# A gated delta-rule layer with an FP4 feed-forward: rows load first, weights quantised in parts, small matmuls in five pieces, a new order on every engine

### What is the reference?

```python
# x: 8 sequences, 1024 steps, 256 wide; 16 heads of 16
x = x + attn(layernorm(x)); x = x + ffn(layernorm(x))
# attn: q, k normalised per head; alpha, beta = sigmoid(x @ W + b)
def step(S, inp):
    Sk = einsum('bhij,bhj->bhi', S, k_t)
    S = a * (S - b * Sk[..., :, None] * k_t[..., None, :]) + b * v_t[..., :, None] * k_t[..., None, :]
    return S, einsum('bhij,bhj->bhi', S, q_t)
# ffn: rows and weights on an FP4 grid, a scale for every 16 values
gate = fp4_linear(x, w_gate); y = fp4_linear(x, w_up)      # 256 -> 704
return fp4_linear(silu(gate) * y, w_down)                  # 704 -> 256
```

### What does the change do?

- Loads: the projection weights, six of eleven tiles of the gate and up weights and the first rows are asked for first; the rest of the weights after. The quantisation of weights is cut into parts (gate and up in two, down in one) whose steps stand between the steps of the first chunks; so are their transposes.
- The first turns are written out (`head()`); from n = 4 on each engine follows a new `turn(n)`. Many stages work on another chunk relative to n, and several PSUM banks change hands (for example the Gram products move from ps_qk to ps_c1, the update from ps_c1 to ps_qk).
- The two halves of read, Gram, solve, attend and update are joined; attend and update stand next to each other.
- The bias is added on VectorE (`biased`) instead of by a matmul; the decays are spread by one matmul instead of two.
- `whole_a`, `whole_c` and `state_decayed` move from GpSimd to VectorE, `h_out` from VectorE to GpSimd, `lanes_even` from VectorE to ScalarE. The products of the inverse lie so that the sums read neighbouring elements.
- `turn_o` waits for the output row, not for the state; `read` waits for the state.

```diff
             def products(m, w):
-            return prod[:, m * w ** 3:(m + 1) * w ** 3].rearrange("p (i j k) -> p i j k", i=w, j=w)
+            return prod[:, m * w ** 3:(m + 1) * w ** 3].rearrange("p (i k j) -> p i j k", i=w, k=w)
...
+            def read(m):
+                pe.wait_ge(state_ready, m)
+                read_states(m, 0)
+                read_states(m, 1).then_inc(s_read, 1)
...
+            def attend(m):
+                pe.wait_ge(w_ready, m + 1)
+                solve(m, 0, KQ_Q, W, ps_vg)
+                solve(m, H8, KQ_Q, W, ps_vg).then_inc(aw_done, 1)
...
-                nc.tensor.matmul(ps_tr[:, D:D + NG], ones_row[:], bias[:], start=False, stop=True).then_inc(vg_projected, 1)
...
+                nc.tensor.matmul(ps_c1[:, 0:HALVES * B], sel[:].rearrange("p h j -> p (h j)"), gcm[:, m & 1], start=True, stop=True).then_inc(gc_done, 1)
...
             # TensorE
             def turn(n):
+                at(n - 2, attention_out)
+                at(n - 1, read)
+                at(n - 4, turn_hq)
+                at(n - 1, turn_rd)
+                at(n - 3, gate_up_2)
+                at(n - 3, gate_up_0)
+                at(n + 2, turn_xn_a)
+                at(n + 1, gram_all)
+                at(n - 3, gate_up_1)
+                at(n + 2, project_qk)
+                at(n - 1, solve_all)
                 at(n - 4, down_low)
+                at(n, spread_decays)
+                at(n - 4, down_high)
+                at(n - 1, attend)
+                at(n - 1, update_all)
+                at(n + 2, turn_kq)
+                at(n - 1, turn_o)
+                at(n - 2, turn_xq)
                 at(n + 2, project_vg)
...
             # VectorE: outputs(n - 1) stands last; the next turn begins so
+                at(n - 1, whole_a)
+                at(n, key_decays)
+                at(n + 1, norm_sums)
+                at(n, read_scales)
+                at(n + 1, norm_floor)
+                at(n + 1, norm_guess)
+                at(n - 4, h_take)
+                at(n - 2, state)
+                at(n - 1, whole_b)
...
+            head()
+            for n in range(4, NT + 4):
+                turn(n)
```

More of the change, by code:

```diff
@@ L267, in build @@
         x_mag = sem("x_mag")
+        x_added = sem("x_added")
         x_taken = sem("x_taken")
@@ L494, in key_ends, with x_out, rstd_of_a, head @@
                                  over(tok[:, m & 1, 2], DH), ALU.mult).then_inc(kt_ready, 1)
-            def turn(n):
-                at(n, whole_c)
+            def x_out(m):
+                pool.wait_ge(x_taken, m + 1)
+                nc.gpsimd.tensor_tensor(blocks(xq[:]), blocks(qx["r"][:, 0:D]), over(qx["scale"][:, 0:NB_X], FP4_BLOCK), ALU.mult).then_inc(xq_ready, 1)
+            def rstd_of_a(m):
+                pool.wait_ge(var_a, m + 1)
+                layer_norm_scale(ln_a).then_inc(rstd_a, 1)
+            def head():
+                rstd_of_a(0)
+                rstd_of_a(1)
+                newton_steps(0)
+                rstd_of_a(2)
+                gates(0)
+                pack_scales(0)
+                newton_steps(1)
+                key_ends(0)
+                gates(1)
+                pack_scales(1)
+                chunk_decays(0)
+                rstd_of_a(3)
+                newton_steps(2)
+                rstd_of_a(4)
+                gates(2)
+                pack_scales(2)
+                chunk_decays(1)
+                chunk_decays(2)
+                key_ends(1)
+                rstd_of_c(0)
+                newton_steps(3)
+                gates(3)
+                rstd_of_a(5)
+                pack_scales(3)
+                key_ends(2)
+                x_out(0)
+                rstd_of_c(1)
+                gates(4)
+                chunk_decays(3)
+                newton_steps(4)
+                pack_scales(4)
+                key_ends(3)
+                rstd_of_a(6)
+                x_out(1)
+            def turn(n):
+                at(n - 4, h_out)
+                at(n + 1, newton_steps)
+                at(n - 2, rstd_of_c)
+                at(n + 1, gates)
+                at(n, chunk_decays)
+                at(n + 1, pack_scales)
+                at(n, key_ends)
                 at(n - 2, x_out)
-                at(n + 1, chunk_decays)
-                at(n + 2, newton_steps)
-                at(n + 2, gates)
                 at(n + 3, rstd_of_a)
[L503 to L509, removed]
+            head()
+            for n in range(4, NT + 4):
+                turn(n)
         @block.scalar
@@ L653, in turn, with head @@
-            def turn(n):
+                spread(xa[:], ln_a, junk).then_inc(var_a, 1)
+            def head():
+                spread_a(0)
+                normal_a(0)
+                keep_xnT(0)
+                keep_raw(0)
+                spread_a(1)
+                keep_kp(0)
+                keep_kq(0)
+                squares(0)
+                normal_a(1)
+                keep_xnT(1)
+                keep_gram(0)
+                half_tanh(0)
+                spread_a(2)
+                lanes_even(0)
+                keep_raw(1)
+                keep_kq(1)
+                decays(0)
+                normal_a(2)
+                keep_kp(1)
+                squares(1)
+                keep_rdT(0)
+                keep_xnT(2)
+                half_tanh(1)
+                keep_raw(2)
+                spread_a(3)
+                keep_kp(2)
+                keep_kq(2)
+                keep_gram(1)
+                normal_a(3)
+                keep_xnT(3)
+                lanes_even(1)
+                squares(2)
+                decays(1)
+                spread_a(4)
+                keep_gc(0)
+                half_tanh(2)
+                lanes_even(2)
+                squares(3)
+                keep_w(0)
+                decays(2)
+                gu_a_magnitude()
+                keep_gram(2)
+                keep_raw(3)
+                keep_oT(0)
+                normal_a(4)
+                keep_kp(3)
+                spread_c(0)
+                keep_kq(3)
+                keep_gc(1)
+                keep_xnT(4)
+                normal_c(0)
+                keep_rdT(1)
+                spread_a(5)
+                half_tanh(3)
+                squares(4)
+                lanes_even(3)
+                x_magnitude(0)
+                keep_w(1)
+                keep_gram(3)
+                keep_oT(1)
+                gu_b_magnitude()
+                keep_xqT(0)
+                keep_gate_up_0()
+                decays(3)
+                keep_raw(4)
+                half_tanh(4)
+                down_w_magnitude()
+                normal_a(5)
+                keep_gate_up_3()
+                keep_gate_up_1()
+                spread_c(1)
+                keep_gate_up_6()
+                keep_gate_up_2()
+                keep_rdT(2)
+                keep_kp(4)
+                keep_gate_up_4()
+                normal_c(1)
+                keep_kq(4)
+                keep_gate_up_7()
+                keep_gate_up_5()
+                spread_a(6)
+                keep_gc(2)
+                keep_down_0()
+                keep_down_1()
+                silu(0)
+                keep_xnT(5)
+                lanes_even(4)
+                keep_w(2)
+                h_magnitude(0)
+                x_magnitude(1)
+                keep_raw(5)
+                squares(5)
+                decays(4)
+                keep_gram(4)
+                keep_gc(3)
@@ L664, in turn @@
-                at(n - 1, spread_c)
-                at(n - 1, normal_c)
-                at(n + 2, keep_gram)
-                at(n + 2, decays)
-                at(n - 2, silu)
-                at(n + 3, normal_a)
-                at(n + 3, keep_xnT)
-                at(n, keep_w)
-                at(n - 1, x_magnitude)
-                at(n + 3, keep_raw)
-                at(n + 1, keep_gc)
-            turns(turn, weights, turned_weights)
+            head()
+            for n in range(4, NT + 4):
+                turn(n)
@@ new lines, in turn_down_0, with turn_down_1, attention_out @@
+            def turn_down_0():
+                pe.wait_ge(down_w_quantised, 1)
+                pe.wait_ge(gu_w7_kept, 1)
+                transposed_wide(w_down_rows[:, 0 * F:1 * F], FFN_BANKS[0:2]).then_inc(down_w0_turned, 1)
+            def turn_down_1():
+                pe.wait_ge(down_w0_kept, 1)
+                transposed_wide(w_down_rows[:, 1 * F:2 * F], FFN_BANKS[0:2]).then_inc(down_w1_turned, 1)
+            def attention_out(m):
+                pe.wait_ge(oT_ready, m + 1)
+                if m == 0:
+                    pe.wait_ge(w_loaded, 16)
+                for c in range(KC):
+                    last = nc.tensor.matmul(ps_f1[:, 0:D], oxT[:, 0, c, :], woutT[:, c, :], start=(c == 0), stop=(c == KC - 1))
+                last.then_inc(y_ready, 1)
@@ new lines, in gram_all, with gate_up_1, project_qk @@
+            def gram_all(m):
+                if at_an_end(m):
```

(271 more changed lines are left out.)

1064 lines of the change are left out of this document (591 added, 473 removed).

### What did one profiled run look like?

One profiled execution on the slowest core, in us unless ns is written; L12 is line 12 of the kernel. 1 busy time (PEld: TensorE's weight loads), 2 busy tenths in 40 slices (PEclk: granted clock), 3 DMA queues, 4 the chain that ended last, 5 costly groups with the idle time before them and its releaser, 6 DMA issues.

```text
span 1695.3 us, 99399 instructions
## 1 busy us (share of the span) xinstructions
PE 1522.6 (90%) x44962; PEld 1026.7 (61%) x44962; DVE 1379.8 (81%) x3286; ACT 781.0 (46%) x2256; POOL 849.4 (50%) x1869
## 2 busy tenths in 40 slices
PE   4288999999999999999999999999999999999996
PEld 2155666666666666666666666666666666666664
DVE  2857888898888888888988988898888889888863
ACT  3234445445444544544454454545444544544322
POOL 2235546555555555555555545555554655555420
PEclk9579999999999999999999999999999999999988
DMA  3132323333333333333333333333332333333220
GB/s 99 27 74 41 72 58 77 65 72 61 69 71 69 66 66 72 60 72 68 70 67 68 71 62 66 73 71 62 74 68 63 71 66 72 61 75 68 64 41 13
DMA packets 467562, 110.35 MB, mean 65 GB/s; under 512 B 415810, under 2 KB 450242, under 8 KB 467138
## 3 DMA queue, kind: packets, MB, share of 16 engines
q1 hardware_dynamic: 467138, 104.00, 30.5%
HBM read 53.58 MB, written 41.94 MB: 56 GB/s over the span
## 4 chain that ended last, share of the span: by engine, by line
DVE 59%; PE 16%; issue 9%; POOL 9%; ACT 5%; DMA 1%; SPq 0%; DVEq 0%; POOLq 0%; ACTq 0%
DVE ta L990 5%; DVE mid L984 5%; DVE gam L1180 4%; PE ps_c L738 3%; PE ps_f L690 3%; DVE qh_r L929 3%; DVE tok L1172 3%; DVE qh_amax L916 3%; DVE S L1066 3%; DVE qh_r L938 3%; DVE qh_r L934 3%; DVE ss L1024 2%; PE ps_c L815 2%; DVE hid L1190 2%; POOL ln_a L432 2%
## 5 line engine op out<-in xcount | busy, mean ns | idle before, releaser
L756 PE MATMUL ps_f<-wguT,xqT 128*128 128x512 f32 (+1 forms) x768 | 353.5, 584 | 1.0 <-ACT xqT L597 1.0
L445 POOL TENSOR_TENSOR xq<-qx_r,qx_scale 128x256 f32<-128x256 f32 x64 | 75.2, 1176 | 344.1 <-DVE qx_r L938 344.1
L763 PE MATMUL ps_f<-wdT,hqT 128*128 128x256 f32 (+1 forms) x768 | 216.9, 412 | 3.2 <-DVE hid L1191 2.2
L756 PEld LDWEIGHTS ps_f<-wguT,xqT 128*128 128x128 f32 x768 | 131.2, 190 | 90.7 <-issue 65.2
L1091 DVE TENSOR_TENSOR x<-ps_c,xc 128x256 f32<-128x256 f32 x64 | 27.2, 425 | 173.2 <-PE ps_c L815 173.2
L763 PEld LDWEIGHTS ps_f<-wdT,hqT 128*128 128x128 f32 (+1 forms) x768 | 133.6, 193 | 42.0 <-issue 23.1
L542 ACT ACTIVATE junk<-xa 128x256 f32<-128x256 f32 x64 | 26.7, 416 | 277.5 <-DMA xa<-in_x 277.5
L319 POOL TENSOR_TENSOR prod<-ta 128x512 f32<-128x512 f32 x64 | 68.9, 1076 | 143.9 <-DVE ta L990 143.9
L858 PE MATMUL ps_tr<-wprojT,oxT 128*128 128x512 f32 x256 | 134.5, 650 | 1.4 <-ACT oxT L631 1.4
L748 PEld LDWEIGHTS ps_qk<-KQ,KP 32*32 32x32 f32 x8192 | 84.5, 106 | 61.8 <-issue 56.7
L720 PEld LDWEIGHTS ps_c<-R,tpa 32*32 32x32 f32 x8192 | 81.5, 106 | 63.2 <-issue 63.1
(11 more groups left out here) (163 smaller groups left out, 3753.5 us busy)
## 6 DMA issues: line engine op xcount, KB each, us to landing
gram_dram<-gram SPq DMA_DIRECT2D x64, 256.0 KB, 3.3
lane<-gram_dram SPq DMA_DIRECT2D x64, 256.0 KB, 3.3
ta_dram<-ta SPq DMA_DIRECT2D x64, 256.0 KB, 2.3
tpa<-ta_dram SPq DMA_DIRECT2D x512, 32.0 KB
xa<-in_x SPq DMA_DIRECT2D x64, 128.0 KB, 2.7
ktz<-kt SPq DMA_DIRECT2D x512, 16.0 KB
xc<-in_x SPq DMA_DIRECT2D x64, 128.0 KB, 3.4
out_dram<-outb SPq DMA_DIRECT2D x64, 128.0 KB, 2.6
```

Source lines behind the costliest of these rows:

```text
L445: nc.gpsimd.tensor_tensor(blocks(xq[:]), blocks(qx["r"][:, 0:D]), over(qx["scale"][:, 0:NB_X], FP4_BLOCK), ALU.mult).then_inc(xq_ready, 1)
L756: last = nc.tensor.matmul(FFN_BANKS[i][:, 0:hi - lo], xqT[:, c, :], wguT[:, c, lo:hi], start=(c == 0), stop=(c == KC - 1))
L763: last = nc.tensor.matmul(ps_f2[:, 0:D], hqT[0:w, c, :], wdT[0:w, c, :], start=(c == 0), stop=(c == FC - 1))
```

### What were the times without the change?

| | before |
|---|---|
| median of three executions | 1695.65 us |
| profiled execution, its own time | 1696.99 us |
| its span in the trace | 1695.3 us |
| TensorE busy (matmuls) | 1522.6 us, 90% |
| VectorE busy | 1379.8 us, 81% |
| ScalarE busy | 781.0 us, 46% |
| GpSimd busy | 849.4 us, 50% |
| mean granted TensorE clock | 0.96 |

### What was expected?

The prediction took TensorE, together with one wait for VectorE, as the bound: 64 turns of 22.7 us (21.4 work, 0.5 waits, 0.8 issue) make 1453 us, plus 123 us outside, 1576 us, between 1525 and 1630.

### Faster or slower?

Run time went up by 10.8%.

The kernel after takes 1880.84 us (median; 1877.36 to 1908.15) against 1695.48 us before (now the median of four executions): a ratio of 1.108, with a 95% interval of 1.105 to 1.111. The forecast was 1576 us. The execution of 1908.15 us was a slow one, and the ratio leaves it out.

What follows compares the result with a forecast made beforehand.

Steps and rivals of the forecast that it cites:

- the turn comes to 22.7 us: Each steady turn: 21.4 us of TensorE work, 0.5 us of waits with VectorE and 0.8 us for issue.
- TensorE bounds the kernel, together with one wait for VectorE: Steady turns before: TensorE works about 22.8 of 24.2 us and idles 1.33 us for VectorE to finish state S.
- TensorE's work in the new order: Steady turn: joined halves save 0.8 us, the bias matmul 0.4, the decay spreading 0.25; about 21.4 us is left.
- The turn before: Kernel before: 33 turns of 24.2 us between 400 and 1200 us, and about 147 us outside 64 turns.
- The issue wait: Attend and update back to back, 256 matmuls with their weight loads: 0.8 us a turn allowed for issue.
- VectorE near 21 us a turn, and 0.5 us of waits with TensorE: Steady turn: VectorE, 20.7 us before, stays near 21 us; 0.5 us allowed for the two engines' waits.
- The start: From 50 to 100 us: weight quantisation spread over the first chunks gives back 20 to 25 us, leaving 123 us outside turns.
- The way to the other side: Five joined groups each stall 1 us for issue: turn 26.9 us, kernel about 1845 us; chance of slower 0.04.

### Why was the prediction wrong?

**The main cause.** The forecast was 7% less time; measured was 10.8% more. In the new order one chunk's turn is closed by a loop through SyncE's queue: when an update ends, eight key copies are issued (5.97 us), behind them the store of the inverse, which must land, then eight loads (5.14 us), which must land before solve; solve, down and attend lead to the next update. The turn went from 24.65 to 27.98 us. In the chain of waits of the kernel after SyncE's queue has 24% of the span and the DMA 20%; before, they had 0% and 1%. With one of eight key copies and one of eight loads the kernel took 1687.9 us, 193 us less than the 1880.8 of the kernel after, which is the whole loss of 185 us; with all copies made but half of them issued by ScalarE it took 1779.1 us, 102 us less at equal bytes. These two runs show that the copies in this queue are the cost. How its cost divides between SyncE's issue time, the landing of what stands behind the copies, and traffic is open.

**The step that failed: "the turn comes to 22.7 us".** It was TensorE's work plus 0.5 us for waits between TensorE and VectorE plus 0.8 us for issue. SyncE's queue had no term in it, as if its list ran alongside. Measured was a turn of 28.0 us, set by that queue. The queue isn't busy all the time, so no busy share shows it. The old trace had the number that mattered: SyncE waited 258.5 us in 33 turns for the inverse, 7.8 us of slack a turn. The new list puts the key copies, which wait for the end of update, in just that place, and the inverse is needed by solve half a turn later. After the change SyncE waits 13.0 us in all, between 400 and 1200 us, for the inverse, and TensorE 2.1 us a turn for the loads.

**TensorE bounds the kernel, together with one wait for VectorE.** Before the change this is half of the picture: TensorE was the busier (377.81 of 400 us), but the chain of waits gave VectorE 59% of the span and TensorE 16%. After it, it is not so: the matmuls are busy for about 23.3 of 28.0 us (332.38 in 400). TensorE's work in the new order was forecast at 21.4 us. With one key copy and one load of eight it is 22.2 us (357.84 us busy in 400, in a turn of 24.8 us), so this term was 0.8 us short.

**The turn before was misread.** The sum starts from a turn of 24.2 us and 147 us outside 64 turns. Two starts of the same group of matmuls 48 turns apart give 24.65 us, which leaves 118 us outside. The two slips cancel: with 1.5 us less a turn and 24 us less outside, as forecast, the sum is 64 * 23.15 + 94 = 1576 us again. That the total is not touched is luck; about 0.4 of the 0.8 us above comes from it.

**The clock was held constant.** With 2 us waits ahead of solve and inside update, the granted clock in the steady turns is 0.90 to 0.91, where it was 0.98 to 0.99. In one turn it is 0.72 from solve, behind a wait of 3.4 us for the loads, to the end of update (823 to 835.2 us), and 1.00 in the 16 us of steady matmuls that follow. The down product's matmuls, which follow the wait, took 519 ns for 405, 12 of them a turn, 1.4 us. With the wait for the loads gone (one copy and one load of eight) they took 409 ns. A wait on TensorE costs more than its own length here.

**The issue wait.** Allowed 0.8 us a turn; in the kernel after it is 1.9 us inside update alone, and 2.1 us in the kernel with one key copy and one load of eight. The term was right in kind and less than half in size. It is not the main cause: with half of the down product put between attend and update, 55.4 us of issue wait inside update (in 29 turns) became 7.7, and the kernel took 1894.4 us (one execution). Where no copy is waited for, the same edit gave 36 us (1687.9 to 1652.4).

**VectorE near 21 us a turn, and 0.5 us of waits with TensorE.** Both came out lower: 276.5 us busy in 400 is 19.4 us, and TensorE waits for VectorE under 0.1 us a turn (1.3 us in 29 turns). The sums of 512 products went from 1053 and 1095 ns to 676 and 674 ns. VectorE is not the limit; it waits 106.3 / 28 = 3.8 us a turn for the store of the inverse.

**The start.** Forecast to give back 20 to 25 us; everything outside 64 turns fell by 28 us, from 118 to 90. A little better than forecast, and hidden by the 213 us that the turns cost.

**The way to the other side.** The prediction named one way to a slower kernel: each of the five joined groups of small matmuls stalls for 1 us, 1845 us in all. The time is close to 1881 by luck, the mechanism isn't the one measured: there is one stall of 1.9 us a turn, inside update, and 0.2 us in the other groups together, and taking that stall away alone did not make the kernel faster.

**Pages and traces.** The Trainium skill, "DMA: Bandwidth & Descriptors", section "Issuing engines are not separate DMA queues", says that initiating DMAs on several engines saves only the sequencer's time to initiate them, "which is usually small relative to the DMA itself". That it is small doesn't hold here: eight key copies of 16 KB took 5.97 us to issue, eight loads of 32 KB 5.14 us, while a load landed in 2.5 us, and moving half was worth 102 us at equal bytes. That only the initiating time is saved no run here shows: the store of the inverse also landed in 2.0 us, for 3.1. The Trainium skill, "Runtime: NRT & Kernel Launch", section "Instruction fetch mechanics", says that TensorE's instructions come through a small buffer, refilled in blocks of 256, and that this is mostly hidden. Attend and update are 512 instructions in a row, and the trace has a stall of 1.9 to 2.1 us a turn inside them; whether it is such a refill no run here shows.

### What carries over to other kernels?

List the DMA queue like an engine: write down, in the order of its list, what each item waits for and how long its issue takes, and close the loops over one turn through it; a queue that is idle half of the time can still set the turn. An item that waits for the end of a turn must not stand ahead of one that the middle of the next turn needs; but look for what the moved item holds up in its new place, as here moving the key copies behind the loads made it 2001 us. Splitting many small copies over two issuing engines is the edit that kept all work and gained.

When a new order takes slack out of all lists at once, ask for every wait of the old trace how long it was idle there, since that slack is the first thing that the new order spends.

### What did the runs show of the hardware?

- Issuing a copy cost SyncE 0.4 to 0.6 us most times, and a larger one no more than a small one: 0.59 us for 16 KB, 0.49 us for 32 KB, 0.43 us for the store of 256 KB. Now and then one took 1.1 to 1.6 us, so eight of 16 KB came to 5.97 us and eight of 32 KB to 5.14 us.
- The store of 256 KB landed 3.1 us after its issue (median) where eight key copies were issued right ahead of it, and 2.0 us in the variants of that kernel in which seven or four of the eight were taken out of SyncE's queue, or all eight were put behind the loads.
- A stall inside a run of small matmuls moves with the run: in the kernel with one key copy and one load of eight, 512 instructions in a row, it stood inside update (68.6 us in 32 turns); with half of the down product between, it stood ahead of or inside attend (38.1 us in 33) and update (13.4 us). The run of 256 of the Gram products (ps_c<-KQ,KP), which follows 3.3 us of gate and up matmuls and transposes, waited only 3.2 us in 29 turns.
- Some VectorE instructions were shorter in the kernel after, where three of GpSimd's large instructions had moved to VectorE: the scan of 272 elements took 718 ns for 1082, the add on 48 elements 269 ns for 968, the scaling of the x row to the grid 419 ns for 1299. Whether GpSimd's instructions, running at the same time, had lengthened them was not tested.
